# The last layer's final product computed node-major, 128 nodes of both lanes at a time, without the turn back

### What does this kernel compute?

```python
x = _layernorm(x + _L0_gnn_ref(x, adj, adj, ...))       # 5 gated steps
x = _layernorm(x + _L1_gnn_ref(x, adj, adj, Theta1, bias))
x = _layernorm(x + _L2_gnn_ref(x, adj, q, k, v))        # masked attention
x = _layernorm(x + _L3_gnn_ref(x, adj, Ws, bias))

def _L3_gnn_ref(x, adj, Ws, bias):
    L = _scaled_laplacian(adj)
    out = x @ Ws[0]
    Tx1 = L @ x
    out = out + Tx1 @ Ws[1]
    Tx2 = 2.0 * L @ Tx1 - x
    out = out + Tx2 @ Ws[2]
    return out + bias
```

### What does the change do?

The outer product of the last layer is now a set of four blocks B. A block is 128 nodes of both lanes: the Laplacian's columns are the stationary operand, and the split features of both lanes, laid side by side in one tile, are the moving one (2 lanes x 128 features). The bank holds nodes by features, so nothing is turned, and `hT` is not used. A block reads both halves of both lanes. The bias, now one number per column, is added by VectorE as it reads the bank into `x_nat`; statistics and normalization read `x_nat`. For that the bias is loaded as a row on all partitions (two broadcasts, early in the kernel). The apart treatment of the last unit is gone: each block has one store. The planned times of all stages are new ones, so the order of instructions differs on every engine, also in the three earlier layers.

```diff
-STAGES += [("XA", 3), ("Y", 3), ("Z", 3), ("ZT3", 3)]
+STAGES += [("XA", 3), ("Y", 3), ("B", 3), ("BN", 3)]
...
-    "ZT3": [("Z turn", "pe", TURN, "bank0", "=Z_lo1@p hT_copied"),
-            ("norm stats", "dve", 385, "norm_steps", "bank0")] + NORM[2:],
+    "B": [("B x", "pe", 444, None, "t_copied@r m_copied"),
+          ("B hi0", "pe", 4 * PASS, None, "=B_x n_hi@e"),
+          ("B lo0", "pe", 2 * PASS, None, "=B_hi0 n_lo@e"),
+          ("B hi1", "pe", 4 * PASS, None, "=B_x n_hi@o"),
+          ("B lo1", "pe", 2 * PASS, "bank1", "=B_hi0 =B_lo0 =B_hi1 n_lo@o")],
+    "BN": [("norm summed", "dve", 430, "norm_steps", "bank1")] + NORM[1:],
...
+            for lane in range(LANES):
+                sp.dma_start(bias_row[:, lane, :], bias_out.partition_broadcast(P)).then_inc(bias_row_loaded, 16)
...
-                if STAGES[LIST[i][1]][0] == "ZT3" and u != last_unit:
+                if STAGES[LIST[i][1]][0] == "BN":
                     sp.wait_ge(sig["normed"][u], At(i).now("normed") + 1)
-                    sp.dma_start(out[u // HALVES, :, chunks(u), :], x_nat[u][:]).then_inc(stored, 16)
-            u = last_unit
-            sp.wait_ge(last_normed_begun, 1)
-            sp.dma_start(out[u // HALVES, :, h_of(u) * HC, :], x_nat[u][:, 0, :]).then_inc(stored, 16)
-            sp.wait_ge(stored, 16 * (UNITS + 1))
+                    sp.dma_start(out[:, :, u, :].rearrange("l p d -> p l d"), x_nat[u][:]).then_inc(stored, 16)
+            sp.wait_ge(stored, 16 * UNITS)
...
+                if op[:2] == "B ":
+                    rows = slice(u * P, (u + 1) * P)
+                    block_out = bank1[u][:, 0:HN].rearrange("p (l d) -> p l d", l=LANES)
+                if op == "B x":
+                    wait("m_copied")
+                    for lane in range(LANES):
+                        wait("t_copied", lane * HALVES + u // HC)
+                        pe.matmul(block_out[:, lane, :], t_f[lane * HALVES + u // HC][:, u % HC * P:(u % HC + 1) * P],
+                                  late_sum[:, L0, :], start=lane == 0, stop=False, skip_group_check=True)
+                if op in ("B hi0", "B hi1"):
+                    h = int(op[-1])
+                    for lane in range(LANES):
+                        wait("n_hi", lane * HALVES + h)
+                    for c in range(h * HC, (h + 1) * HC):
+                        for lap in (lapT_hi, lapT_lo):
+                            pe.matmul(block_out, lap[:, c, rows], n_hi_both[:, :, c, :],
+                                      start=False, stop=False, skip_group_check=True)
+                if op in ("B lo0", "B lo1"):
+                    h = int(op[-1])
+                    for lane in range(LANES):
+                        wait("n_lo", lane * HALVES + h)
+                    for c in range(h * HC, (h + 1) * HC):
+                        mm = pe.matmul(block_out, lapT_hi[:, c, rows], n_lo_both[:, :, c, :],
+                                       start=False, stop=c == C - 1, skip_group_check=True)
+                    if op == "B lo1":
+                        mm.then_inc(sig["bank1"][u], 1)
...
+                    elif kind == "BN":
+                        dve.wait_ge(bias_row_loaded, 16 * LANES)
+                        done = dve.tensor_tensor(x_nat[u][:], b1.rearrange("p (l d) -> p l d", l=LANES), bias_row[:],
+                                                 ALU.add)
...
-            u = last_unit
-            act.wait_ge(sig["normed"][u], GIVEN[-1]["normed"])
-            act.dma_start(out[u // HALVES, :, h_of(u) * HC + 1, :], x_nat[u][:, 1, :]).then_inc(stored, 16)
```

More of the change, by code:

```diff
@@ L202 @@
 SHARED_FOR["Y", FIRST_XA[1] + 1] = [("weights b", 0)]
[L205 to L218, removed]
@@ L219 @@
-DVE_FREES, POOL_FREES = 50, 90
-PLAN = {
[82 rows of a table removed]
-    23: (80373, 81669, 89385, 90681), 31: (116891, 117291, 125573, 126869), }, "norm moments": {
-    20: (71789, 75378, 81824, 81674), 24: (90708, 87990, 96522, 99113), 28: (107169, 108806, 113649, 118428),
-    32: (129625, 126281, 132942, 132083), }, "norm n_hi": { 20: (74160, 77553, 84936, 84089),
-    28: (109648, 111613, 116035, 120300), }, "norm n_lo": { 20: (74637, 78030, 85458, 84758),
-    28: (110363, 112090, 116512, 120777), }, "norm normed": { 20: (73349, 76818, 84296, 83449),
-    24: (91940, 89222, 97754, 100631), 28: (108956, 110973, 115280, 119660), 32: (130857, 127817, 134507, 133315), },
-    "norm rstd": { 20: (72499, 76088, 82869, 82199), 24: (91210, 88492, 97024, 99901),
-    28: (108184, 109693, 114151, 118930), 32: (130127, 126783, 133777, 132585), }, "norm stats": {
-    20: (71277, 74866, 81289, 80904), 24: (90196, 87478, 96010, 98601), 28: (106657, 108086, 113137, 117916),
-    32: (129113, 125769, 132430, 131571), }, "norm summed": { 20: (70815, 74196, 80569, 80164),
-    24: (89734, 87016, 95548, 97313), 28: (105417, 107319, 112370, 117149), }, "norm var_eps": {
-    20: (72274, 75863, 82101, 81974), 24: (90985, 88267, 96799, 99676), 28: (107959, 109468, 113926, 118705),
-    32: (129902, 126558, 133219, 132360), },
@@ new lines @@
+PLAN = {
[72 rows of a table added]
+    129848, 131732),}, "norm n_hi": {20: (73829, 77074, 84424, 83232), 28: (109037, 111872, 115309, 119449),},
+    "norm n_lo": {20: (74306, 77551, 84901, 85601), 28: (109804, 112349, 115786, 119926),}, "norm normed": {20:
+    (72943, 76434, 83784, 82592), 24: (90188, 92560, 97242, 101654), 28: (108397, 110414, 114669, 118809), 32:
+    (127837, 129998, 132079, 133271),}, "norm rstd": {20: (72093, 75704, 83054, 81862), 24: (89458, 90650, 96512,
+    100874), 28: (107625, 109134, 113534, 118079), 32: (127026, 128851, 131318, 132541),}, "norm stats": {20:
+    (70871, 74460, 81707, 80640), 24: (87686, 88571, 95498, 99860), 28: (106098, 107527, 112520, 117065), 32:
+    (126012, 127452, 129336, 131220),}, "norm summed": {20: (70409, 73790, 81025, 80178), 24: (87224, 88109, 95036,
+    97754), 28: (104858, 106760, 111753, 116298), 32: (125455, 126895, 128779, 130663),}, "norm var_eps": {20:
+    (71868, 75479, 82496, 81637), 24: (89233, 90038, 96287, 100649), 28: (107400, 108909, 113309, 117854), 32:
+    (126801, 128626, 131093, 132009),},
@@ L318 @@
 }
 SHARED_PLAN = {
-    "adj hi": (22031, 22815, 23642, 24426,), "adj lo": (24900, 27680, 29800, 31880,),
-    "adjT hi": (5442, 6900, 7700, 8900,), "adjT lo": (6114, 7572, 8372, 9572,), "biases": (13385,),
-    "degree": (28275, 31940, 34215, 35380,), "diagonal": (27020, 31220, 33300, 34660,), "dinv": (40072,),
-    "dinv row": (40172,), "keep warm": (4630, 7204,), "lap diagonal": (51782, 54672, 57562, 61082,),
-    "lap hi": (54408, 56995, 60656, 63601,), "lap lo": (59752, 61722, 64452, 65842,),
@@ L325 @@
-    "lap rows": (50172, 52422, 55312, 58202,), "lap scaled": (53440, 56121, 59475, 62727,), "negative": (42083,),
[3 rows of a table removed]
+    "adj hi": (22806, 23633, 26558, 33086), "adj lo": (25181, 27321, 30141, 33776), "adjT hi": (5200, 6900, 7700,
+    8900), "adjT lo": (5872, 7572, 8507, 9572), "biases": (14558,), "degree": (30142, 33392, 34997, 36267),
+    "diagonal": (26661, 31561, 32281, 35256), "dinv": (41156,), "dinv row": (41256,), "keep warm": (4630, 7930),
+    "lap diagonal": (53112, 60068, 66003, 70231), "lap hi": (63283, 81053, 97261, 100481), "lap lo": (63973, 91320,
@@ L329 @@
+    97951, 110876), "lap rows": (51502, 53752, 57018, 61753), "lap scaled": (59966, 70008, 75858, 88209),
[3 rows of a table added]
 }
@@ L341 @@
         GIVEN[-1][op[3]] = GIVEN[-1].get(op[3], 0) + 1
[L344 to L352, removed]
-    port = {"dve": 0, "pool": 0}
-    ready = {e: set() for e in ENGINES}
-    shares = {key for key, (e, _, _) in nodes.items() if e == "pool" or e == "dve" and name_of(key) in SHARES_PORT}
-    for key, (e, _, before) in nodes.items():
-        for b in before:
-            after[b].append(key)
-        waits[key], at[key] = len(before), start.get(key, 0)
-        if not before:
-            ready[e].add(key)
-    def choice(e):
-        other = port["pool" if e == "dve" else "dve"]
-        return min(((max(free[e], at[key], other if key in shares else 0), urgency[key], e, str(key), key)
-                    for key in ready[e]), default=None)
-    choices = {e: choice(e) for e in ENGINES}
-    while any(choices.values()):
-        t, _, e, _, key = min(x for x in choices.values() if x)
-        ready[e].remove(key)
-        begun[key] = t
-        free[e] = t + nodes[key][1]
-        changed = {e}
-        if key in shares:
-            port[e] = free[e] - (DVE_FREES if e == "dve" else POOL_FREES)
-            changed |= {"dve", "pool"}
-        for n in after[key]:
-            d = nodes[n][0]
-            at[n] = max(at[n], free[e] + HOP[e][d])
-            waits[n] -= 1
-            if not waits[n]:
-                ready[d].add(n)
-                changed.add(d)
-        for d in changed:
-            choices[d] = choice(d)
-    assert len(begun) == len(nodes)
-    return begun
@@ L391, in graph @@
-def graph():
```

(104 more changed lines are left out.)

### Where does the old version spend its time?

The page is one execution under the profiler, slowest core; times in us unless marked ns, Lnnn a source line. Parts: engine busy times, 40 slices in busy tenths (PEclk is TensorE's granted clock), DMA queues, the critical chain, the costliest instruction groups (busy, mean ns, idle before and its releaser), DMA issues.

```text
span 140.0 us, 3020 instructions; the slowest of 8 cores (138.9 to 140.0 us)
## 1 busy us (share of the span) xinstructions
PE 133.0 (95%) x1072; PEld 129.8 (93%) x1072; DVE 102.6 (73%) x332; ACT 90.7 (65%) x235; POOL 53.6 (38%) x73
## 2 busy tenths in 40 slices
PE   6979999999999999999999999999999999999960
PEld 6859999999999999999999899999999999999940
DVE  0458889599997878596999997374986986622673
ACT  3757699987687679999957833524698475324230
POOL 1000008969642269999423406230110261420131
PEclk9999999999999999999999999999999999999998
DMA  3899800000000420000000000000000000000112
GB/s 129 132 297 248 295 10 5 0 5 0 0 0 5 38 37 0 7 0 0 2 0 5 2 0 0 0 5 0 0 7 0 0 0 5 0 0 0 42 38 75
DMA packets 3135, 4.86 MB, mean 35 GB/s; under 512 B 560, under 2 KB 1456, under 8 KB 3120
## 3 DMA queue, kind: packets, MB, share of 16 engines
q1 hardware_dynamic: 2976, 4.59, 13.2%
q10 hardware_dynamic: 144, 0.07, 0.2%
HBM read 4.13 MB, written 0.53 MB: 33 GB/s over the span
## 4 chain that ended last, share of the span: by engine, by line
PE 81%; DVE 7%; DMA 5%; ACT 2%; issue 1%; SPq 1%; POOLq 1%; POOL 0%; DVEq 0%
PE bank L672 10%; PE bank L679 10%; PE bank L673 10%; PE bank L656 6%; PE bank L651 6%; PE bank L652 6%; PE bank L646 6%; PE bank L826 5%; DMA At_f<-adjT 5%; PE bank L733 4%; PE bank L768 3%; PE bank L767 3%; PE bank L773 2%; PE bank L814 1%; PE bank L816 1%; PE bank L815 1%
## 5 line engine op out<-in xcount | busy, mean ns | idle before, releaser
L1214 POOL TENSOR_TENSOR rstd<-rstd,neg_half 128x2 f32<-128x2 f32 x16 | 11.1, 698 | 40.1 <-DVE rstd L1117 40.1
L1210 POOL TENSOR_TENSOR t_lo<-hT,t_hi 128x256 fp32r<-128x256 f32 x16 | 11.8, 743 | 31.9 <-ACT t_hi L876 31.9
L672 PE MATMUL bank<-adjT_hi,n_hi 128*128 128x256 f32 x64 | 16.7, 286 | 0.0
L673 PE MATMUL bank<-adjT_lo,n_hi 128*128 128x256 f32 x64 | 16.4, 282 | 0.0
L876 ACT ACTIVATE n_hi<-bank 128x256 fp32r<-128x256 f32 x24 | 9.3, 389 | 8.7 <-PE bank L768 7.8
L679 PE MATMUL bank<-adjT_hi,n_lo 128*128 128x256 f32 x64 | 12.3, 287 | 0.0
L1041 DVE TENSOR_TENSOR n_lo<-bank,n_hi 128x256 fp32r<-128x256 f32 x24 | 10.1, 421 | 2.9 <-ACT n_hi L876 2.5
L672 PEld LDWEIGHTS bank<-adjT_hi,n_hi 128*128 128x128 f32 x64 | 12.1, 189 | 0.1
L673 PEld LDWEIGHTS bank<-adjT_lo,n_hi 128*128 128x128 f32 x64 | 12.2, 190 | 0.0
L651 PE MATMUL bank<-m_hi,w_hi 128*128 128x256 f32 x40 | 11.6, 293 | 0.0
L1041 DVE TENSOR_TENSOR q_lo<-bank,q_hi 128x256 fp32r<-128x256 f32 x24 | 10.1, 420 | 1.9 <-ACT q_hi L876 1.3
(11 more groups left out here) (161 smaller groups left out, 481.8 us busy)
## 6 DMA issues: line engine op xcount, KB each, us to landing
At_f<-adjT SPq DMA_DIRECT2D x4, 256.0 KB, 6.6
A_f<-adj SPq DMA_DIRECT2D x1, 1024.0 KB, 9.8
late_raw<-late_w SPq DMA_DIRECT2D x1, 576.0 KB, 10.6
x_in<-x SPq DMA_DIRECT2D x2, 256.0 KB, 5.3
w_raw<-w_w SPq DMA_DIRECT2D x1, 384.0 KB, 8.3
out<-x_nat SPq DMA_DIRECT2D x3, 128.0 KB, 1.9
dinv_row<-dinv_scratch SPq DMA_DIRECT2D x1, 256.0 KB, 4.9
u_raw<-u_w SPq DMA_DIRECT2D x1, 128.0 KB, 6.9
```

Source lines behind the costliest of these rows:

```text
L672: pe.matmul(b1, n_hi[k][:, c, :], mat_hi[:, c, own], start=start and c == 0, stop=False)
L673: pe.matmul(b1, n_hi[k][:, c, :], mat_lo[:, c, own], start=False, stop=False)
L1210: pool.tensor_tensor(t_lo[k][:, own], hT[u][:], t_hi[k][:, own].bitcast(F32), ALU.subtract)\
L1214: pool.tensor_tensor(rstd[u][:, 1, :], rstd[u][:, 0, :], neg_half[:, 0:HC], ALU.pow)\
```

### What were the times without the change?

| | before |
|---|---|
| median of 3 runs | 141.31 us (140.96 to 141.58) |
| span of the profiled execution | 140.0 us (the cores: 138.9 to 140.0) |
| TensorE (PE) busy | 133.0 us, 95% |
| VectorE (DVE) busy | 102.6 us, 73% |
| ScalarE (ACT) busy | 90.7 us, 65% |
| GpSimd (POOL) busy | 53.6 us, 38% |
| granted TensorE clock, all cores | 0.992 to 0.999 |
| PE's waits, 22 us to its last instruction | one, 0.2 us, for `hT` at line 776 |
| PE's other waits, at the start | 1.1 us for constants, 0.7 us for `adjT_hi` |
| share of the chain that ended last | PE 81%, DVE 7%, DMA 5% |

### What was expected?

TensorE was taken to bound the last layer, followed by a final chain. Turns 0.7 us off, chain 0.5 less, store 0.3 back: summed as 0.9 us off 141.31, forecast 140.4 us, range 139.4 to 141.8.

### Did it help?

New time over old: 0.9952, so close to no change.

| | before | after |
|---|---|---|
| median of 14 runs each | 141.50 us | 140.83 us |
| ratio, 95% interval | | 0.9952 (0.9932 to 0.9972) |
| span of the profiled execution | 140.0 us | 138.8 us |
| granted TensorE clock, all cores | 0.992 to 0.999 | 0.990 to 1.000 |

The change makes the kernel faster by 0.68 us (0.48% of 141.50). Runs that the clock disturbed are left out of the ratios, not of the medians in this table.

What follows compares the result with a forecast made beforehand.

Steps and rivals of the forecast that it cites:

- the half per cent: Forecast case for the whole kernel: time within half a per cent of the kernel before, chance 0.27.
- faster: Forecast case for the whole kernel: the change makes it faster, chance 0.58, against 0.15 for slower.
- Six of the eight turns stand ahead of the last pass: 0.7 us off the stream.: Last layer, TensorE: a turned half costs 0.11 us; six of eight leave the stream ahead of the last pass, 0.7 us off.
- The product with x: Last layer, TensorE: the fp32 product stays the same 256 columns, in two pieces; only the turns leave the stream.
- The chain from the last pass to the store: 3.7 to 3.2 us.: End of the last layer: from TensorE's last pass to the store's issue, 3.70 us becomes 3.2 us, 0.5 less.
- A whole store instead of a half: 0.3 us back.: End of the kernel: the last store is 128 KB for 64 KB, 1.9 for 1.6 us, giving 0.3 us back.
- VectorE's additions have room.: Last layer: VectorE's extra addition, about 0.4 us a block, fits, as VectorE was busy 2.35 of 6 us.
- the stall of 2 us: Last layer: first block waits for the last unit's split Y; with order gaps and VectorE's queue, 2 us, giving 142.4 us.
- The new orders can gain almost nothing, since TensorE did not wait there; they can only open gaps.: Earlier layers: the new instruction orders gain almost nothing, since TensorE did not wait there, and can only open gaps.

### Why was the prediction right, and where its terms were off?

The forecast was 140.4 us from 141.31, 0.9 us less; measured were 0.68 us less (0.48%, interval 0.28 to 0.68%). The direction holds, though 0.48% lies just inside the half per cent for which the prediction gave 0.27, and not in its "faster". The main reason holds too: the new form of the last product shortens both TensorE's stream and the chain behind its last pass. With that form alone and the old orders the ratio was 0.9958; with the new orders alone and the old form it was 0.9998. **The form of the last product is what made the kernel faster**, and most of that comes after TensorE has finished: the stretch from the last Laplacian pass to the end went from 5.70 to 5.17 us.

- *"Six of the eight turns stand ahead of the last pass: 0.7 us off the stream."* This is the step of the sum that failed. Four stood there. The last unit but one was turned at 134.10 us, after the last pass had begun at 133.98, and the last unit later still. Four turns cost 0.36 us by the spacing of TensorE's records. The product with x, which comes in two pieces of 128 columns per block instead of one of 256, and the passes around it together took 0.13 us more (median of the cores); the prediction had put that at nothing, and no run separates the two. With the form alone the stream was shorter by 0.23 us, a third of the term.
- *The chain from the last pass to the store: 3.7 to 3.2 us.* Right in kind, too small in size. On the slowest core it went from 3.70 to 2.94 us. Taking out copy and turn and putting in the addition brought the statistics 0.65 us nearer to the last pass (1.15 to 0.50 us). From the statistics to the normalized values the prediction had 1.91 us, but that begins at the statistics of the last unit but one (134.52 us) and ends where the chain goes over to GpSimd's last instruction (136.43); the last unit itself took 1.79 us (135.41 to 137.20), and the last block takes 1.81. The normalization was priced at the 0.73 us that it took out of the bank; out of `x_nat` it took 0.60.
- *A whole store instead of a half: 0.3 us back.* From the last normalized value to the end the median core took 2.26 us for 2.04: 0.22 back.
- *VectorE's additions have room.* Right, and the stall of 2 us, feared because a block needs both lanes' halves, did not come: TensorE was busy for all of 120 to 132 us, and on the slowest core no instruction there began more than 0.21 us after the one ahead of it, although VectorE's work doubled in the last 6 us of these (2.35 to 4.67 us).
- *The new orders can gain almost nothing, since TensorE did not wait there; they can only open gaps.* Wrong in its reason; that the orders came out even was luck. TensorE did wait: in the last gated step of the first layer, near 78 us, 16 of its instructions took 2.42 us in the old orders and 1.90 us in the new ones, on every core. The table of waits of the kernel before has only one of 0.2 us after 22 us, and misses this, because a matmul's recorded span (0.28 to 0.39 us) is longer than the usual 0.12 us to the next one and covers most of such a wait. The new orders also opened a gap. Their plan put GpSimd's last pass over the Laplacian beside VectorE's normalization of a unit. That pair of instructions takes 0.57 us alone, and took 1.98 us there; TensorE waited 0.41 us for the result, on every core. With that one pass moved about 6 us forward the kernel ran 0.42 us faster than the changed one, at 0.9901 of the kernel before. So 0.52 us gained and 0.41 us lost nearly cancel, which is why the orders alone came out even (0.9998, 0.9980 to 1.0015). Between about 30 and 115 us, over the same instructions, the new orders took 0.19 us less in all (84.95 to 84.76 us). What they change in the start stays open: each core waits there for its first loads, and one and the same instruction began up to 1.4 us apart on the cores of one profile (28.57 to 29.93 us), which hides the rest.

The sum, as the form's terms measured: 0.23 of the stream, 0.75 of the chain, less 0.22 for the store, is 0.76 us, where 0.9 was forecast. The total came near by luck: the overestimate of the stream (0.7 for 0.23) and the underestimate of the chain (0.5 for 0.75) partly cancelled, and so did the orders' gain and loss. With the 0.19 us that the orders took off between 30 and 115 us the records make 0.95 us; the measured interval is 0.40 to 0.96 us, and the start, where the cores differ, is in no term.

### What carries over to other kernels?

When a step is taken out of a full engine's stream, count which of its instances really stand ahead of the engine's last needed instruction; the others belong to the chain behind it, where whatever delays the last result counts in full. A step there that changes an operand's place, here from the bank to SBUF, changes its price too, so take the row with the new operand. Where an engine's recorded spans overlap, a busy share of 100% and an empty list of waits do not show that it never waited: count the time over the same instructions in both kernels. A plan that moves background work on GpSimd should keep long passes away from VectorE's instructions that gate TensorE: a look at the durations of one VectorE group beside GpSimd's timeline finds such a place.

### What did the runs show of the hardware?

VectorE's normalization of 128x128 fp32 from SBUF to SBUF took about 0.33 us an instruction alone, and was drawn out where GpSimd subtracted one SBUF tensor from another (128x256 or 128x512) at its start. Beside GpSimd's short operands (128x2, 0.70 us) it was not drawn out: 0.34 us at 84.60 us of the changed kernel, where GpSimd's had begun 0.12 us before. In the changed kernel the first instruction began at 111.96, during GpSimd's pass from 111.89 to 112.63, and ended at 112.71; the second began at 112.63, 0.05 us after GpSimd's next pass had begun, and ended at 113.94, 0.09 us after that pass. So one instruction of 0.33 us lasted 1.31 us, and two in a row were each held for a whole pass. With the Laplacian's pass moved away, the second instruction took 0.33 us again. The three totals of the pair are 0.57 us alone, 1.01 beside one pass of 0.74 us, 1.98 beside passes of 0.73 and 1.27 us.

The Trainium skill, "SBUF — State Buffer", section "Who interferes with whom", says that VectorE's two-port modes, which `tensor_scalar` can enter, contend with GpSimd for a shared port pair, and that whichever issues first holds it for the whole instruction while the other fully blocks. The trace agrees: each of the two ended 0.08 to 0.09 us after GpSimd's pass. The recorded starts do not always tell which came first. In the kernel before, one such instruction is recorded from 85.93 us, with the one ahead of it on VectorE ending at 86.01; GpSimd's pass began at 86.02, and VectorE's instruction still took 0.91 us and ended 0.08 us after that pass.

By the same section, a VectorE instruction with at most one SBUF input outside those modes does not contend. The trace agrees in the one case looked at: VectorE's 128x512 masking, which reads the bank and one SBUF tensor, took 0.69 us beside GpSimd's pass of 1.27 us over the Laplacian where that was moved (they began at 105.53 and 105.61 us), and 0.68 us elsewhere.
